# Graph network on one core: the node work placed between the edge quads

## Chip, core and metric

The kernel runs on one core of one Trainium2 chip. The metric is the device time of one execution in microseconds (us). Five engines run their own instruction streams and meet at semaphores: PE (TensorE, matrix products into PSUM), DVE (VectorE), ACT (ScalarE), POOL (GpSimd, which here issues the gathers) and SP (which here issues the other transfers).

## What is computed

Two graph layers over 6250 nodes of 160 features (64 scalars, 32 vectors of 3) and 200000 edges, sorted by destination. Everything is float32. Cut to what matters:

```
h = silu(edge_features @ W_fc1 / sqrt(NEF));  w = h @ W_fc2          # fc1, fc2: 12 (8) -> 100 (64) -> 192
e0, e1 = (x0 @ W_l1_0) * z, (x1 @ W_l1_1) * z                        # the table, 160 wide, a row per node
messages = products of w, e0[src], e1[src], edge_attr                # gathered rows
ns, nv = segment_sum(messages, dst)                                  # 448 sums for each node
out = sc(x) + lin2(ns, nv)           # layer 0: c_s * sc + c_x * lin2
out = cos(angle) * sc(x) + sin(angle) * lin2                         # layer 1, angle = 0.1 * lin3(ns) * z
x = layernorm(x + out)
```

Layer 0 has 12 edge features and 100 hidden units, layer 1 has 8 and 64. Layer 1's table is made from layer 0's output, so all of layer 0 must end before layer 1's first gather.

## The kernel before

Edges are worked on in quads: 4 tiles of 128 edges, 392 quads in each layer. For a quad k the stages are:

- POOL issues four indirect transfers, one for each tile, which gather 128 table rows each (`edge_pool`). Four quads of gather buffers exist, so POOL waits only for the messages of quad k-4.
- PE makes the hidden layer for two quads at a time (`fc1`), ACT applies silu (`hidden`), and PE makes the 192 weights of each edge (`fc2_mm`, four products of 192 columns).
- DVE writes the one-hot matrices (L719) and the four message products (L693 to L698) and signals `msg`.
- PE sums the messages of the quad into a window of 48 nodes (`sums`, L612: 16 products; the low half of PE's columns holds 256 columns of sums, the upper half 192), adds a carry from the quad before (L619), and signals `seg`. The sums of even and odd quads lie in two PSUM banks (`ps_acc[b]`).
- ACT copies the sums to `flush` (`evac`, L661) and SP stores the 48 rows to `acc` in memory (`sums_store`). Later windows overwrite the rows that they share; the carry makes the last write complete.

PE's order in a step is fc1 (even quads), fc2 of quad k+1, sums of quad k; before the sums it waits for `evac` of quad k-2, before the carry for that of quad k-1. ACT's order is `hidden(k + 2)`, then `evac(k - 1)`.

Around the edges stand the other phases, each closed by `phase_barrier`, at which all engines meet:

- setup: loads, the table of layer 0 (50 tiles, two products each: L466, L467), windows and checks of the destinations, weights, and zeros written over all of `acc` for layer 0 (`zero_rows`, ten transfers of 1120 KB);
- the node phase of each layer (`node_pe`, `node_act`, `node_dve`, `node_pool`): 50 tiles of 128 nodes in 10 chunks of 5. For each tile PE turns the 448 sums (four transposes, L888), DVE or ACT copies them (L950, L967), and PE makes six products (`lin`: L897, L898, L904); then residual, mean, square, root and scaling, and in layer 0 another turn and the table of layer 1 (L927, L928, L466, L467). In layer 1 DVE also works out sine and cosine in 21 dependent steps a chunk (L1072 to L1089). Layer 0's node phase also zeroes layer 1's `acc`.

## Time and profile before

| | us |
|---|---|
| median of 3 runs | 4459.38 |
| the runs | 4444.87, 4459.38, 4460.27 |
| the profiled execution, its own time | 4439.59 |
| its span, first to last instruction | 4437.4 |

Busy in that span: PE 3940.3 us (89%), its weight loads 2842.1 (64%), POOL 3012.2 (68%), DVE 2550.2 (57%), ACT 982.0 (22%). The sums of the prediction are made against the span. The stages follow each other at about 88, 2062, 2286 and 4260 us.

### The profile page before, as it was taken

The numbers are of one execution on the slowest core, as the hardware profiler recorded it, in microseconds if no ns is written. First come the engines' busy times: TensorE is split into PE (matmuls) and PEld (weight loads), VectorE is DVE, ScalarE is ACT, GpSimd is POOL, SyncE is SP. The second block draws the span as 40 slices with busy tenths as digits, with TensorE's granted clock in tenths as the row PEclk, the third lists the DMA queues.
The fourth block names the chain that finished last, engine by engine and source line by source line (L and its number), as shares of the span: only waits on it lengthen the run. The fifth ranks groups of instructions, "written<-read, shape, count | busy, mean of one in ns | idle before, by whom it ended". The sixth has DMA issues, their size and how long they took to land.

```text
span 4437.4 us, 120326 instructions
## 1 busy us (share of the span) xinstructions
PE 3940.3 (89%) x38160; PEld 2842.1 (64%) x38160; DVE 2550.2 (57%) x6979; ACT 982.0 (22%) x2681; POOL 3012.2 (68%) x3202
## 2 busy tenths in 40 slices
PE   7988888888888888887989889998998889998988
PEld 5666666666666666665766666666666666666666
DVE  2666666666666666664336666665666666666636
ACT  2222222222222222221332222222222222222224
POOL 2777777777777777773147777777777777777720
PEclk9999999999999999998989999999999999999989
DMA  7333333333333333335623333333333333333333
GB/s 247 89 88 87 88 88 87 88 88 88 87 88 88 88 87 87 88 88 151 207 74 87 85 86 86 86 86 86 87 86 86 86 86 86 86 86 86 86 97 108
DMA packets 307563, 425.89 MB, mean 96 GB/s; under 512 B 86898, under 2 KB 239318, under 8 KB 307390
## 3 DMA queue, kind: packets, MB, share of 16 engines
q0 software_dynamic: 155008, 273.49, 25.1%
q1 hardware_dynamic: 152048, 151.65, 11.1%
q8 instruction: 23, 0.38, 0.0%
q10 hardware_dynamic: 462, 0.19, 0.0%
q14 instruction: 22, 0.18, 0.0%
HBM read 318.23 MB, written 106.76 MB: 96 GB/s over the span
## 4 chain that ended last, share of the span: by engine, by line
POOL 54%; issue 31%; PE 11%; DMA 1%; POOLq 1%; DVE 0%; SPq 0%; ACT 0%; DVEq 0%; ACTq 0%
POOL work L565 54%; PE ps L904 3%; PE ps L888 1%; PE ps L467 1%; PE ps L466 1%; PE ps L898 1%; PE ps L897 1%; DMA work<-x_t 1%; PE ps L612 1%; PE ps L572 1%; POOLq L286 0%; DMA work<-table,work 0%; PE ps L593 0%; PE ps L927 0%; POOLq L209 0%
## 5 line engine op out<-in xcount | busy, mean ns | idle before, releaser
L565 POOL DMA_INDIRECT work<-table,work x3136 | 2965.3, 946 | 966.5 <-issue 954.4
L612 PE MATMUL ps<-work 128*48 128x96 f32 (+1 forms) x25088 | 1545.0, 267 | 413.3 <-DVE work L698 404.6
L612 PEld LDWEIGHTS ps<-work 128*48 128x48 f32 x25088 | 1365.6, 124 | 652.1 <-issue 570.2
L572 PEld LDWEIGHTS ps<-w2s,work 100*128 100x128 f32 (+1 forms) x6272 | 1001.0, 189 | 485.0 <-issue 480.1
L572 PE MATMUL ps<-w2s,work 100*128 100x192 f32 (+1 forms) x6272 | 1233.1, 338 | 1.3 <-ACT work L638 1.3
L719 DVE SCALAR_TENSOR_TENSOR work<-ps,dst_win,y_all 128x192 f32<-128x192 f32 x3136 | 1087.6, 408 | 181.2 <-PE ps L572 180.1
L693 DVE TENSOR_TENSOR work<-ps,work 128x256 f32<-128x256 f32 x784 | 332.7, 424 | 1376.4 <-DMA work<-table,work 1375.3
L638 ACT ACTIVATE work<-ps 100x512 f32<-100x512 f32 (+1 forms) x784 | 466.0, 595 | 2187.4 <-PE ps L593 1957.9
L661 ACT ACTIVATE work<-ps 128x256 f32<-128x256 f32 x784 | 296.1, 378 | 803.1 <-PE ps L619 796.2
L619 PE MATMUL ps<-work 112*1 112x256 f32 (+1 forms) x3128 | 464.7, 351 | 0.0
L593 PE MATMUL ps<-attr_sb,w1s 12*100 12x512 f32 (+1 forms) x1568 | 430.5, 625 | 18.7 <-DMA attr_sb<-attr 18.7
L694 DVE TENSOR_TENSOR work<-ps,work 128x384 f32<-128x384 f32 x784 | 428.9, 547 | 0.0
L698 DVE TENSOR_TENSOR work<-ps,work 128x384 f32<-128x384 f32 x784 | 428.4, 546 | 0.0
L696 DVE TENSOR_TENSOR work<-ps,work 128x256 f32<-128x256 f32 x784 | 324.6, 414 | 0.0
L593 PEld LDWEIGHTS ps<-attr_sb,w1s 12*100 12x100 f32 (+1 forms) x1568 | 87.9, 145 | 187.7 <-issue 187.7
L904 PE MATMUL ps<-lin2s,work 128*128 128x161 f32 (+3 forms) x800 | 153.7, 324 | 1.6 <-DVE work L950 0.9
L619 PEld LDWEIGHTS ps<-work 112*1 112x1 f32 x3128 | 72.1, 81 | 105.1 <-issue 4.5
L904 PEld LDWEIGHTS ps<-lin2s,work 128*128 128x128 f32 (+1 forms) x800 | 123.9, 198 | 20.4 <-issue 18.4
L1152 POOL DMA_DIRECT2D out<-work x10 | 8.7, 868 | 178.8 <-DVE work L1122 178.8
L648 ACT ACTIVATE work<-src_all 128x8 int32 (+1 forms) x392 | 81.4, 208 | 143.5 <-DMA work<-table,work 130.4
L1146 POOL DMA_DIRECT2D x_t<-work x10 | 5.7, 574 | 135.7 <-ACT work L1009 135.7
L888 PE MATMUL ps<-ident,work 128*128 128x128 f32 (+1 forms) x400 | 64.0, 294 | 25.4 <-DMA work<-x_t 25.4
(109 smaller groups left out, 920.7 us busy)
## 6 DMA issues: line engine op xcount, KB each, us to landing
work<-table,work POOLq DMA_INDIRECT x3136
acc<-work SPq DMA_DIRECT2D x784, 48.0 KB
acc<-work SPq DMA_DIRECT2D x784, 36.0 KB
acc<-zeros SPq DMA_DIRECT2D x20, 1120.0 KB, 7.2
work<-acc SPq DMA_DIRECT2D x20, 1120.0 KB, 5.4
attr_sb<-attr SPq DMA_DIRECT2D x394, 24.0 KB
table<-work POOLq DMA_DIRECT2D x20, 400.0 KB, 5.5
work<-x_t SPq DMA_DIRECT2D x30, 240.0 KB, 3.4
```

The costliest lines, as they stand in the source:

```text
L565: pool.indirect_dma_start(gath[:, GT * b + k, :], None, table[l], bass.IndirectOffsetOnAxis(ap=src_i[:, b, k:k + 1], axis=0)).then_inc(s.g ...
L572: ins = nc.tensor.matmul(ps_w[b][:, k, 0:WCOL], hid[0:L["hid"], b, k * P:(k + 1) * P], w2s[l][:, :], start=True, stop=True)
L593: nc.tensor.matmul(ps_hid[r][0:L["hid"], :], w1s[l][rows, :], attr[rows, b, :], start=True, stop=True).then_inc(s.fc1, 1)
L612: ins = nc.tensor.matmul(at[a], onehot[:, b, q, a * WIN:(a + 1) * WIN], m[a], start=q == 0 and a % 2 == 0, stop=end and a % 2 == 1, skip_g ...
L619: ins = nc.tensor.matmul(ps_acc[b][h * HALF:h * HALF + 1, 0:cols], carry[0:HALF + WIN, h, j:j + 1], flush[0:HALF + WIN, 1 - b, 0:cols], st ...
L638: return nc.scalar.activation(hid[0:L["hid"], b, :], ps_hid[b][0:L["hid"], :], ACT.Silu, scale=L["fc1_scale"])
L693: v.tensor_tensor(p0[:, :, 0:S0], w[:, :, 0:S0], h0, mult)
L694: v.tensor_tensor(p0[:, :, S0:FEAT].rearrange("p t (i u) -> p t i u", i=3), w[:, :, S0:BLK].unsqueeze(2).to_broadcast([P, QT, 3, V0]), h1, ...
L696: v.tensor_tensor(p1[:, :, 2:5:2, :], w[:, :, BLK:BLK + S0].rearrange("p t (a c) -> p t a c", c=V0), h0.rearrange("p t (a c) -> p t a c", ...
L698: return v.tensor_tensor(p1[:, :, 0:7:3, :], w[:, :, BLK + S0:WCOL].unsqueeze(2).to_broadcast([P, QT, 3, V0]), h1, mult)
L719: v.scalar_tensor_tensor(onehot[:, b, q, :].rearrange("p (a w) -> p a w", a=4), ps_iota[b].unsqueeze(1).to_broadcast([P, 4, WIN]), dst_win ...
L904: ins = nc.tensor.matmul(o[:, at:at + cols], mid_t[0:n_q, k, q * P:(q + 1) * P], lin2s[l][0:n_q, q, :], start=l == 1 and q == 0, stop=q == ...
```

## The change

- Both node phases go. The node work is placed between the last 175 quads of the same layer, in chunks of three tiles: a chunk every 12 quads, from quad 216 on (`quads`, `hook`). A hook is called after each step; step j of chunk c carries a small piece. What is left after the last quad (the end of chunk 14, chunks 15 and 16) runs alone (`chunks_left`). The schedule is only used when the destinations prove that each chunk's rows are final in time; these data satisfy it, so the edge path is taken.
- The quads number 391, the last with three tiles; nodes are worked on in 49 tiles.
- Node work gets one PSUM bank (`ps_node`, bank 7), so the sums have one bank (`ps_acc`, bank 6). PE now waits for `evac` of quad k-1 before the sums of quad k, and ACT does `evac` ahead of `hidden`. The carry products are 48 rows instead of 1.
- Zeroing of `acc` goes, apart from the last two tiles of 128 rows. Setup's table work is in 17 chunks of three tiles with four products each (`table_mm`).
- A node tile needs five products instead of six: the scalars of x are turned in the unused 64 columns.
- Layer 1's hidden units of two tiles stand in the upper 64 rows: fc1 writes two halves of PE's columns, fc2 reads two halves of its rows.
- The stores of the node work are issued by SP instead of POOL.

```diff
+CH = 3
+NC = -(-TILES // CH)
+STEPS = 12
+FIRST = 18
+LOOPED = 14
+LEFT = NQ - STEPS * (FIRST + LOOPED)
...
-        ps_acc = [ps[:, 6 + b, 0:LOW] for b in range(2)]
+        ps_acc = ps[:, 6, 0:LOW]
+        ps_node = ps[:, BANK, :]
         ps_iota = [ps[:, 2 + 2 * b, WCOL:WCOL + WIN] for b in range(2)]
...
+        def quads(eng, step, hook):
+
+            for j in range(QT):
+                step(0, j)
+            with eng.Fori(1, STEPS // QT * FIRST) as it:
+                for j in range(QT):
+                    step(it, j)
+
+            def steps_of(c, n):
+                for j in range(n):
+                    step((c + FIRST) * (STEPS // QT) + j // QT, j % QT)
+                    hook(c, j)
+            steps_of(0, STEPS)
+            with eng.Fori(1, LOOPED) as c:
+                steps_of(c, STEPS)
+            steps_of(LOOPED, LEFT)
...
-        def zero_rows(sp, l, ch):
-
-            sp.dma_start(acc[l].rearrange("(n p) m -> p n m", p=P)[:, bass.ds(ch * CH, CH), :],
-                         zeros[:, :].unsqueeze(1).to_broadcast([P, CH, ACC])).then_inc(zeroed[l], 16)
...
+        def table_mm(out, xa, xb, l, n):
+            for i in range(n):
+                nc.tensor.matmul(out[:, i * FEAT:i * FEAT + P], xa[:, i * P:(i + 1) * P], lin1a[l][:, :],
+                                 start=True, stop=True)
+            return nc.tensor.matmul(out[:, 0:n * FEAT].rearrange("p (i f) -> p i f", f=FEAT)[:, :, P:FEAT],
+                                    xb[0:n * V0, :], lin1b[l][0:n * V0, 0:n * V0], start=True, stop=True)
...
+        def fc1_mm(l, r, src):
+
+            rows = slice(r * V0, r * V0 + layers[l]["nef"])
+            w = w1s[l][rows, :]
+            if l == 0:
+                return nc.tensor.matmul(ps_hid[r][0:100, :], w, src[rows, :], start=True, stop=True)
+            for h in range(2):
+                ins = nc.tensor.matmul(ps_hid[r][h * HALF:(h + 1) * HALF, 0:2 * P], w,
+                                       src[rows, h * 2 * P:(h + 1) * 2 * P], start=True, stop=True)
+            return ins
...
+        def fc2_mm(l, b):
+            for q in (0, 1, 2, 3) if l == 0 else (0, 2, 1, 3):
+                rows, at = (slice(0, 100), q) if l == 0 else (slice(q // 2 * HALF, (q // 2 + 1) * HALF), q % 2)
+                ins = nc.tensor.matmul(ps_w[b][:, q, 0:WCOL], hid[rows, b, at * P:(at + 1) * P], w2s[l][rows, :],
                                        start=True, stop=True)
             return ins
...
+            def sums(it, j):
+
+                k, b = QT * it + j, j % 2
                 first = isinstance(k, int) and k == 0
-                wait(pe, s.evac, k - 1)
+                wait(pe, s.evac, k)
                 pe.wait_ge(s.msg, k + 1)
-                low, up = ps_acc[b][0:WIN, :], ps_acc[b][HALF:HALF + WIN, :]
-                at = (low[:, 0:FEAT], low[:, FEAT:LOW], up[:, 0:BLK], up[:, BLK:UP])
-                for q in range(QT):
-                    m, end = moving(b, q), first and q == QT - 1
-                    for a in (0, 2, 1, 3):
-                        ins = nc.tensor.matmul(at[a], onehot[:, b, q, a * WIN:(a + 1) * WIN], m[a],
-                                               start=q == 0 and a % 2 == 0, stop=end and a % 2 == 1,
-                                               skip_group_check=True)
+                n = tiles_in(it, j)
+                for q in range(n):
+                    end = first and q == n - 1
+                    for a, h, c, w, m in terms(b, q):
+                        ins = nc.tensor.matmul(ps_acc[h * HALF:h * HALF + WIN, c:c + w],
+                                               onehot[:, b, q, a * WIN:(a + 1) * WIN], m,
+                                               start=q == 0 and c == 0, stop=end, skip_group_check=True)
                 if not first:
-                    wait(pe, s.evac, k)
                     pe.wait_ge(s.carry, it + 1)
-                    for h, cols in enumerate((LOW, UP)):
...
+            def step(it, j):
+                k = QT * it + j
+                if not (isinstance(it, int) and k == 0):
+                    evac(k - 1, (j - 1) % 2)
+                if not (isinstance(it, int) and k + 2 >= NQ):
+                    hidden(k + 2, j % 2)
...
+            def loads(c, n):
+                wait(sp, s.turned, CH * c)
+                settle(sp)
+                sp.dma_start(mid[:, 0:n, 0:ACC], rows_of(acc[l], c, n)).then_inc(s.mid_in, 16)
+                cols = bass.ds(c * CH * P, n * P)
+                if l == 0:
+                    sp.dma_start(mid[:, 0:n, ACC:4 * P], t["x_rows"][:, bass.ds(c * CH, n), 0:S0]).then_inc(s.mid_in, 16)
+                    sp.dma_start(x_all[:, bass.ds(c * CH, n), :], t["x_rows"][:, bass.ds(c * CH, n), :]
+                                 ).then_inc(s.mid_in, 16)
+                    wait(sp, s.lin, CH * c)
                     settle(sp)
...
+            def turn(c, i):
                 if i == 0:
+                    pe.wait_ge(s.mid_in, IN_INC * (c + 1))
+                    wait(pe, s.tab if l == 0 else s.pre, c if l == 0 else CH * c)
+                else:
+                    pe.wait_ge(s.pre if l == 0 else s.lin_o, CH * c + i)
+                for q in range(4):
+                    ins = nc.tensor.transpose(ps_node[:, q * P:(q + 1) * P], mid[:, i, q * P:(q + 1) * P], ident[:, :])
+                ins.then_inc(s.turned, 1)
+
+            def lin(c, i):
+                pe.wait_ge(s.mid_t, CH * c + i + 1)
+                L = layers[l]
+                at, cols = L["at"], L["cols"]
+                nc.tensor.matmul(ps_node[:, 0:FEAT], xt_v[:, i * P:(i + 1) * P], scvs[l][:, :], start=True, stop=False,
+                                 skip_group_check=True)
+                for q in range(3):
+                    nc.tensor.matmul(ps_node[:, at:cols], mid_t[:, q * P:(q + 1) * P], lin2s[l][:, q, :],
+                                     start=False, stop=False, skip_group_check=True)
+                nc.tensor.matmul(ps_node[:, 0:cols], mid_t[:, 3 * P:4 * P], lin3s[l][:, :], start=False, stop=True,
+                                 skip_group_check=True).then_inc(s.lin, 1)
+
+            def xturn(c, n):
+                pe.wait_ge(s.x, c + 1)
+                for i in range(n):
+                    nc.tensor.transpose(ps_node[:, i * P:(i + 1) * P], xn_a[:, i, :], ident[:, :])
+                nc.tensor.transpose(ps_node[0:n * V0, 3 * P:4 * P], xn_f[:, CH * P:CH * P + n * V0], ident[:, :]).then_inc(s.xturn, 1)
+
+            def rows(c, n):
+                pe.wait_ge(s.xt, c + 1)
+                table_mm(ps_node, nx_a, nx_b, 1, n).then_inc(s.tab_mm, 1)
+
+            def hook(c, j):
+                n, n1 = tiles_of(c), tiles_of(c - 1)
+                if j < 2:
+                    if l == 0 and n1:
+                        (xturn, rows)[j](c - 1, n1)
+                elif (j - 2) // 2 < n:
+                    (turn, lin)[j % 2](c, (j - 2) // 2)
+            return hook
...
+            def mid_copy(c, i):
+                act.wait_ge(s.turned, CH * c + i + 1)
+                wait(act, s.lin, CH * c + i)
+                nc.scalar.activation(mid_t[:, :], ps_node, ACT.Copy).then_inc(s.mid_t, 1)
...
+            def hook(c, j):
+                n, n1 = tiles_of(c), tiles_of(c - 1)
+                if j in (2, 4, 6) and (j - 2) // 2 < n:
+                    mid_copy(c, (j - 2) // 2)
+                if l == 0:
+                    if n1 and j < 2:
+                        (xt_copy, tab_copy)[j](c - 1, n1)
+                    if n and j == 9:
+                        stats(c, n)
+                    elif n and j == 11:
+                        keep(c, n)
+                else:
+                    if j in (3, 5, 7) and (j - 3) // 2 < n:
+                        evac(c, (j - 3) // 2)
+                    if j >= 9 and j - 9 < n:
+                        back(c, j - 9, n)
+                    if n1 and j == 1:
+                        stats(c - 1, n1)
+            return hook
...
+            def hook(c, j):
+                n, n1 = tiles_of(c), tiles_of(c - 1)
                 if l == 0:
+                    if j in (4, 6, 8) and (j - 4) // 2 < n:
+                        residual(c, (j - 4) // 2)
+                    if n and j == 8:
+                        mean(c, n)
+                    elif n and j == 10:
+                        finish(c, n)
                 else:
```

On PE, in the loop of layer 0's edges, a step of the kernel before reads as follows (L572 is fc2, L612 the sums, L619 the carry; from the loop's second quad):

```order
L572 MATMUL ps<-w2s,work 128x192 [waits l0_msg,l0_hid]
L572 MATMUL ps<-w2s,work 128x192 x3
L612 MATMUL ps<-work 48x160 [waits l0_msg,l0_evac]
L612 MATMUL ps<-work 48x96 x3
L612 MATMUL ps<-work 48x160
L612 MATMUL ps<-work 48x96 x3
L612 MATMUL ps<-work 48x160
L612 MATMUL ps<-work 48x96 x3
L612 MATMUL ps<-work 48x160
L612 MATMUL ps<-work 48x96 x3
L619 MATMUL ps<-work 1x256 [waits l0_carry,l0_evac]
L619 MATMUL ps<-work 1x192
```

In the changed kernel's chunk loop the same place, at steps j = 2 and 3 of a chunk (L642 is fc2, L681 the sums, L687 the carry, L975 the turn, L982 to L987 `lin`):

```order
L687 MATMUL ps<-work 48x256 [waits l0_carry]
L687 MATMUL ps<-work 48x192
L970 ISA
L975 MATMUL ps<-ident,work 128x128 [waits l0_nt_tab,l0_mid_in]
L975 MATMUL ps<-ident,work 128x128 x3
L667 REGISTER_ALU
L642 MATMUL ps<-w2s,work 128x192 [waits l0_msg,l0_hid]
L642 MATMUL ps<-w2s,work 128x192 x3
L681 MATMUL ps<-work 48x160 [waits l0_msg,l0_evac]
L681 MATMUL ps<-work 48x96 x3
```

The turn of a node tile now stands between the carry of one quad and fc2 of the next, and the wait for `evac` has moved from the carry to the first of the sums.

On ACT, at steps 2 and 3 of the same chunk (L725 is `evac`, L636 silu, L1015 the copy of the turned sums):

```order
L725 ACTIVATE work<-ps 128x256 [waits l0_rows_out]
L718 REGISTER_ALU
L636 ACTIVATE work<-ps 100x512 [waits l0_fc2,l0_fc1]
L1013 ISA
L1015 ACTIVATE work<-ps 128x512 [waits l0_lin,l0_turned]
L239 REGISTER_ALU [waits l0_seg]
L725 ACTIVATE work<-ps 128x256 [waits l0_rows_out]
```

The copy of the turned sums now stands ahead of the next `evac`; both wait for work that PE does one after the other.

## Rows read from the trace of the kernel before

**Rows 1.** Stages: length, busy PE, PEld, DVE, ACT, POOL; clock, DMA share, GB/s.

```profile
0.00:88.30 88.30, 66.40 (x204) 50.49 (x204) 19.41 (x54) 21.60 (x54) 9.42 (x16) 1.00 0.85 290
2062.00:2286.00 224.00, 200.20 (x1100) 150.53 (x1100) 70.75 (x223) 67.23 (x264) 28.93 (x41) 0.89 0.53 176
2286.00:4245.00 1959.00, 1763.44 (x17956) 1261.15 (x17956) 1185.24 (x3127) 406.92 (x1075) 1481.65 (x1567) 0.98 0.34 86
4260.00:4437.40 177.40, 149.79 (x800) 114.39 (x800) 84.01 (x430) 72.05 (x211) 8.68 (x10) 0.86 0.35 112
```

**Rows 2.** Groups by line: busy us, mean ns, idle before by releaser.

```profile
L565 POOL DMA_INDIRECT work<-table,work x3136 | 2965.3, 946 | 966.5 <-issue 954.4 <-ACT work L648 12.1
```

**Rows 3.** Timeline: first and last gather of each layer.

```profile
88.34 1.02 POOL L565 DMA_INDIRECT work<-table,work  x1 [5.49 <-ACT work L648]
...
2047.33 0.95 POOL L565 DMA_INDIRECT work<-table,work  x1 [0.32 <-issue]
...
2285.96 1.02 POOL L565 DMA_INDIRECT work<-table,work  x1 [6.31 <-ACT work L648]
...
4245.08 0.95 POOL L565 DMA_INDIRECT work<-table,work  x1 [0.30 <-issue]
```

**Rows 4.** Waits by total, 600 to 1100 us: us, times, longest.

```profile
PE ps L612 <- DVE work L698: 53.7, 51, 1.2
```

**Rows 5.** Timeline, start of layer 0: fc2 and sums at first, fc2 two quads apart.

```profile
97.65 2.93 PE L572 MATMUL ps<-w2s,work 100*128 100x192 f32 x8
...
100.51 2.88 PE L612 MATMUL ps<-work 128*48 128x160 f32 x32
...
103.32 1.57 PE L572 MATMUL ps<-w2s,work 100*128 100x192 f32 x8
...
112.15 1.57 PE L572 MATMUL ps<-w2s,work 100*128 100x192 f32 x8
```

**Rows 6.** Timeline, layer 0's node phase: PE's weight loads for turn and lin.

```profile
2092.84 0.83 PEld L888 LDWEIGHTS ps<-ident,work 128*128 128x128 f32 x8 [0.17 <-issue]
...
2094.57 0.87 PEld L904 LDWEIGHTS ps<-lin2s,work 128*128 128x128 f32 x6
...
2095.61 0.29 PEld L904 LDWEIGHTS ps<-lin2s,work 64*128 64x128 f32 x2 [0.17 <-issue]
```

**Rows 7.** Timeline: one node tile at the start of that phase.

```profile
2079.76 1.11 PE L888 MATMUL ps<-ident,work 128*128 128x128 f32 x4
...
2085.00 0.38 DVE L1108 SCALAR_TENSOR_TENSOR work<-ps,z_all,x_all 128x160 f32<-128x160 f32 x1 [3.40 <-PE ps L904]
```

**Rows 8.** Groups by line and shape, small operations: busy us, mean ns.

```profile
L661 ACT ACTIVATE work<-ps 128x256 f32<-128x256 f32 x784 | 296.1, 378 | 803.1 <-PE ps L619 796.2 <-PE ps L612 2.8 <-issue 2.2
L967 ACT ACTIVATE work<-ps 128x512 f32<-128x512 f32 x50 | 29.5, 590 | 14.5 <-PE ps L888 13.9
L979 ACT ACTIVATE work<-work 128x160 f32<-128x160 f32 x100 | 41.6, 418 | 51.1 <-DVE work L1102 51.1
L1087 DVE SCALAR_TENSOR_TENSOR work<-work 128x10 f32<-128x10 f32 x80 | 13.6, 170 | 2.7
L991 ACT ACT_TABLE_LOAD x1 | 1.3, 1283 | 0.0
```

**Rows 9.** Setup: ten us of stages, bytes of the first 100 us, last copy.

```profile
40.00:50.00 10.00, 10.00 (x32) 7.73 (x32) 0.00 (x0) 2.87 (x9) 1.05 (x2) 1.00 0.78 259
...
DMA packets 13091, 26.40 MB, mean 264 GB/s; under 512 B 2034, under 2 KB 9942, under 8 KB 12958
...
80.96 0.40 ACT L493 ACTIVATE work<-ps,z_all 128x160 f32<-128x160 f32 x1 [0.89 <-PE ps L467]
```

**Rows 10.** The chain that ended last, between the layers: start, us, what.

```profile
2278.74 3.34 DMA table<-work
2282.25 2.52 POOLq L193
```

**Rows 11.** Queue of PE's instructions, 100 to 2000 us: packets, MB, share.

```profile
q8 instruction: 2, 0.03, 0.0%
```

1073 lines of the change are left out of this document (498 added, 575 removed).

## Prediction

> **What bounds the kernel now.** I read the stages first, then the gathers, then PE. The stages [rows 1] show four parts: setup (88.3 us), the edges of layer 0, a node phase (224 us in which POOL is busy 29), the edges of layer 1 (1959 us), and a node phase (177 us). In the edges POOL issues a gather in 0.946 us and idles 0.31 after it, released by nothing but its own issue [rows 2]. From the first gather of a layer to the last are 1567 steps: 1958.99 us in layer 0, 1959.12 in layer 1 [rows 3], 1.250 us each, so 5.00 us for a quad of four. That cadence is rigid: the reader should see that the 392 quads of a layer last 392 x 5.0 us whatever PE does, as long as PE needs less.
>
> PE needs nearly as much. In 500 us, 100 quads, it waits for DVE's messages 53.7 us in 51 waits [rows 4]: it is free 0.54 us a quad. Just after the start of layer 0, when gathers lie ready, fc2 starts at 103.32 and again, two quads on, at 112.15 [rows 5]: 8.83 us, 4.415 a quad when nothing holds PE. Its slack over 12 quads is 12 x (5.00 - 4.415) = 7.0 us.
>
> So the gathers bound the edges, and the phases around them add in full: 4437.4 = 88.3 + 1959.0 + 238.6 (last gather of layer 0 to first of layer 1) + 1959.1 + 192.3 [rows 3].
>
> **Setup.** PE makes the table at 32 matmul records in 10 us [rows 9]; a tile is four records, so 1.25 us, and 50 tiles take 63. The last copy starts at 80.96, the first gather 7.4 us later [rows 3, 9]. Weight loads take 7.73 / 32 = 0.24 us here [rows 9] against 0.87 / 6 = 0.145 in the node phase [rows 6], though the granted clock reads 1.00 in setup [rows 1]; I price setup by its own row. A chunk of the changed kernel is four products, eight loads, 2.0 us, and two switches between shapes, some 0.3: 2.3 x 16.3 = 38 us. Starting at about 10 us (more must be loaded first) and with the same 7.4 us behind it: first gather at 56. Bytes allow it: 26.4 MB in the first 100 us [rows 9] less 11.5 of zeros not written is 15 MB, 52 us at the 290 GB/s of that stage [rows 1]. I take 57: **-31 us**, between -23 and -38.
>
> **Fewer gathers.** 391 quads, the last of three tiles: five gathers fewer a layer, 10 x 1.25 = **-12.5 us**. POOL's program is otherwise the same.
>
> **Node work among layer 0's quads.** A turn is four loads of 0.83 / 8: 0.42 us. `lin` is five products of 2 x 0.145: 1.45. For a chunk: three of each 5.6, `xturn` 0.4, `rows` 1.1, four extra switches of shape at the 0.17 us that stands before such a load [rows 6], 0.7: 7.8 us. The work must also get past the single bank. The copy of the turned sums (0.59) stands ahead of `evac` (0.378) on ACT [rows 8]: from the turn's start 0.7 until ACT begins, 0.6, 0.4 and hops are 1.9 us, against 0.42 + 1.5 for turn and fc2 on PE. That just fits; I add 0.5 a chunk for it, 8.3 together. Where no hook stands, `evac` ends 0.6 us after `seg` while PE is in fc2 for 1.57 [rows 5]: the moved wait costs nothing there; without that cover it would cost 0.4 to 0.6 a quad, 350 us in all.
>
> 8.3 - 7.0 = 1.3 us a chunk is more than the slack. PE falls behind, POOL first runs ahead (four quads of buffers) and then waits for it: 13 x 1.3 = 17 us, 2 more in the last seven quads, 8 for waits at the loop's turn. Before, the last quads waited for late gathers; with PE behind, some 5 us of that vanish. **+22 us**, between 0 (all hooks inside the slack) and 75 (5 us a chunk).
>
> DVE has 1185 / 392 = 3.0 us of work a quad [rows 1] and gets 4.5 us a chunk more; SP issues five transfers at step 0, 1.18 MB. At the 176 GB/s of the node phase [rows 1], which shares with nothing, they need 6.7 us; PE asks for them about 11 us later. Next late, if they slip, is the turn at step 2, with fc2 and the sums queued behind it.
>
> **Layer 1's quads.** In place of 5.6 the chunk's turn and `lin` cost about 6.0 (the last product has 321 columns). fc1 and fc2 use halves of the array. By the row PE needs 4.415 x 12 + 6.7 + 0.7 = 60.4 us for 60.0: an overrun of at most 6 us. The Trainium skill, TensorEngine Tiling (Array Packing), Key Properties, says that different tiles can execute loads and matmuls in parallel; fc2's 1.57 would fall towards half, and the overrun would be nothing. No row of this kernel has row halves in turn, so this is unshown; I count 0. DVE's 21 dependent steps of 0.17 plus the hop [rows 8], 4.2 us at step 9, make the messages late by up to 3 us once a chunk; POOL does not feel it, being allowed four quads ahead.
>
> ACT loads a table before each square root and again before silu, 1.28 us each [rows 8], twice 14 times a layer. Evac of quad 8, silu, three squares (0.42), load and root end 4.1 us after `seg`, the next `seg` comes 4.4 us later: hidden, barely.
>
> **What is left after layer 0's last quad.** Before, the last gather was issued 14.7 us ahead of the node phase [rows 1, 3], some 3 of it for `evac` and stores: 11.7 to the end of the sums. Now, serial, since one bank serves all: the end of chunk 14 (lin 2.0, residual, mean, squares, table load, root, scaling 5.5, turn, copies and table 5.9) 13.5; chunk 15. Of its tiles each costs a turn 1.1, copy 0.6, lin 3.4 and residual 0.5, at the durations at the start of a node phase (turn 1.11; DVE idles 3.40 us for six products [rows 7]), with hops 5.8: 17.3; then 3.9 and 5.9; chunk 16 with one tile 10.5; store and landing 2.6: 53.7. From landing to the next first gather 3.9, as before (2278.74 + 3.34 = 2282.08 to 2285.96 [rows 3, 10]). 11.7 + 57.6 = 69 for 238.6: **-169.5 us**, 12 either way.
>
> **After layer 1's last quad.** 12 to the end of sums; lin, evac and the 21 steps 7.2; three times copy back and blend 4.4; chunk 15's tiles at 6.4 each 19; steps and blends 8.6; chunk 16 12; statistics between and after 4, store and end 4: 71 for 192.3. **-121 us**, 12 either way.
>
> **Sum.** -31 - 12.5 + 22 - 169.5 - 121 = -312: span 4125, own time 4127 where the profiled execution had 4439.6. The median of the runs before stands 19.8 above that; I add 13 of it, since one of the three runs was only 5 above: **4140**. About 0.5% (22 us) is what a measurement of this kernel can tell from no change.
>
> **Rivals.**
>
> *The hooks fit, setup is fast* (chance 0.14). PE's overrun is 0 and PE's rate in setup is that of the warm stage, 0.145 for 0.24, so bytes bound it at 45 to 50. For it: 0.54 us free a quad. Against it: 8.3 > 7.0. 4140 - 22 - 9 = 4109, with shorter ends 4095.
>
> *The hooks wait* (0.24). Node loads land late behind gathers and stores on SP's queue, or `evac` sits behind a copy that waits for PE. Each chunk then holds PE 3 to 6 us more: 14 x 3 to 6 = 42 to 84 us in layer 0, and as much in layer 1 if its slack is gone. For it: the copies and waits above fit only barely. 4180 to 4290.
>
> *The loop's turn* (0.05). Up to now the loop of four quads takes no instruction transfers, 2 packets in 1900 us [rows 11]; the nearest row to a stall is POOL's queue standing 2.52 us between the layers [rows 10]. The new loop body is three times as long and has hooks. If each of 26 turns cost 2.52 us on PE, 66 us: 4200. The Trainium skill, Runtime: NRT & Kernel Launch, Instruction fetch mechanics, says a taken branch to a target outside the current window forces a fetch before execution can go on.
>
> *Slower than before: PE stays at the lower clock in layer 1* (0.03). With fc1 and fc2 in halves PE is idle a third of the time; in layer 1 the granted clock already reads 0.98 [rows 1]. At the start of layer 0 fc2 took 2.93 us and the sums 2.88, against 1.57 and 1.9 soon after [rows 5]. Halved fc2 1.5, sums 2.9, carry 1.0, fc1 0.5: 5.9 us a quad against 5.0, 352 us over 391 quads: about 4490. It decides from 355 slow quads of 391, nine in ten. Against it: stretches of idleness would stay under 2 us.
>
> **How the numbers follow.** Likeliest 0.52: 4140, its own range 4112 to 4175. Below it 0.14, above it 0.24 + 0.05, slower 0.03, other 0.02. The range 4090 to 4215 leaves out the deep end of the second rival (0.10), the last two (0.05) and 0.04 below. Faster 0.96, within 0.5% 0.01, slower 0.03.
>
> **What would show it.** Right: first gather at 50 to 64; no zero transfers; gathers 1.25 us apart up to quad 216 of each layer and in all of layer 1, but with waits for DVE's messages in layer 0's last third; PE's weight loads dense there; 60 to 80 us from last gather to the next stage. Wrong: PE waiting for `evac`, or for node loads, at every chunk; gathers stretched in layer 1; a slow fc2; or ends twice as long, because every hop of the serial chain costs more than the rows say.

## Result and the profile after

| | before | after |
|---|---|---|
| median of the runs, us | 4458.62 (4444.87 to 4460.27, 4 runs) | 4086.40 (4085.12 to 4089.82, 4 runs) |
| profiled execution: own time, span | 4439.59, 4437.4 | 4086.9, 4085.1 |

The ratio is 0.9173, 95% interval 0.9154 to 0.9192: 8.3% faster. The prediction was 4140, between 4090 and 4215; the kernel is 54 us faster than that and lies 3.6 us below the range.

The stages after, with the cuts at the first and the last gather of each layer. The columns are those of [rows 1]: length, busy time of PE, PE's weight loads, DVE, ACT and POOL with their instructions, granted clock, DMA share, GB/s.

```profile
0.00:54.40 54.40, 25.57 (x136) 22.69 (x136) 20.57 (x65) 17.32 (x53) 13.49 (x23) 0.76 0.86 278
54.40:1144.00 1089.60, 957.99 (x9982) 716.60 (x9983) 658.80 (x1742) 227.49 (x599) 824.11 (x872) 0.99 0.32 88
1144.00:2009.00 865.00, 851.10 (x8663) 659.64 (x8661) 555.32 (x1572) 276.19 (x740) 652.52 (x691) 1.00 0.42 115
2009.00:2070.60 61.60, 36.89 (x222) 29.38 (x218) 13.00 (x51) 16.80 (x49) 0.98 (x2) 0.63 0.17 49
2070.60:3164.00 1093.40, 805.25 (x10446) 598.26 (x10448) 653.25 (x1746) 181.84 (x602) 827.12 (x875) 0.96 0.32 86
3164.00:4023.00 859.00, 740.60 (x8810) 553.82 (x8804) 606.48 (x1857) 239.24 (x724) 649.56 (x688) 0.95 0.39 106
4023.00:4085.00 62.00, 27.05 (x196) 19.80 (x192) 24.04 (x112) 15.28 (x40) 0.95 (x1) 0.71 0.15 42
```

DMA share is the mean busy share of the core's 16 DMA engines; it can read above 1. With node work in the stream (third line) PE is busy 98% of layer 0's last third, and in layer 1 (sixth line) 86%. The two ends are 61.6 and 62 us long, at a granted clock of 0.63 and 0.71 and with PE busy 60% and 44%: serial chains, not work. The gathers that bound each part, to be read against [rows 3] (start, us, engine, line):

```profile
54.44 1.02 POOL L614 DMA_INDIRECT work<-table,work  x1 [5.28 <-ACT work L712]
...
2009.34 0.95 POOL L614 DMA_INDIRECT work<-table,work  x1 [0.30 <-issue]
...
2070.61 0.95 POOL L614 DMA_INDIRECT work<-table,work  x1 [60.32 <-ACT work L712]
...
4023.12 0.95 POOL L614 DMA_INDIRECT work<-table,work  x1 [0.30 <-issue]
```

| term, us | predicted | measured |
|---|---|---|
| setup, first gather | -31 (57) | -33.9 (88.34 to 54.44) |
| ten fewer gathers | -12.5 | -12.5 |
| layer 0: what the gathers take beyond 1562 x 1.250 | +22 | +2.4 (2009.34 - 54.44 = 1954.90) |
| layer 0's last gather to layer 1's first | -169.5 (69) | -177.4 (61.3) |
| layer 1: beyond 1562 x 1.250 | 0 | 0.0 |
| layer 1's last gather to the end | -121 (71) | -130.4 (62.0) |
| sum, against the span 4437.4 | -312 | -352 |
| from the profiled execution to the median | +13 | -0.5 |

Measured terms are differences to the same spans of [rows 3]; the kernel before was itself 0.6 us beyond its 1.250 a step, which closes the sum. The largest single miss is layer 0's overrun, the time by which its gathers run beyond their own rhythm, so the next view is PE between the quads there. One chunk of the timeline, PE only: start, us, line, and idle time before it. L993/L994 is `xturn`, L525/L527 `rows`, L975 the turn, L982 to L987 `lin`, L628 fc1, L642 fc2, L681 the sums, L687 the carry.

```profile
1504.69 1.10 PE L628 MATMUL ps<-attr_sb,w1s 12*100 12x512 f32 x4
...
1514.80 1.10 PE L628 MATMUL ps<-attr_sb,w1s 12*100 12x512 f32 x4
...
1520.50 0.66 PE L975 MATMUL ps<-ident,work 128*128 128x128 f32 x4 [0.79 <-DMA work<-x_t]
...
1522.99 1.84 PE L681 MATMUL ps<-work 128*48 128x160 f32 x31 [0.53 <-DVE work L765]
...
1526.83 1.10 PE L628 MATMUL ps<-attr_sb,w1s 12*100 12x512 f32 x4
...
1537.44 1.10 PE L628 MATMUL ps<-attr_sb,w1s 12*100 12x512 f32 x4
...
1548.04 1.10 PE L628 MATMUL ps<-attr_sb,w1s 12*100 12x512 f32 x4
...
1556.00 0.36 PE L687 MATMUL ps<-work 112*48 112x192 f32 x1
1556.08 0.25 PE L681 MATMUL ps<-work 128*48 128x96 f32 x1
1556.16 0.60 PE L687 MATMUL ps<-work 112*48 112x256 f32 x3
1556.69 1.10 PE L628 MATMUL ps<-attr_sb,w1s 12*100 12x512 f32 x4
```

Fc1 stands once in two quads, so the distance between two of its rows is two quads and their hooks. Without a hook it is 1556.69 - 1548.04 = 8.65, 4.325 a quad; the prediction had 4.415 from [rows 5]. With a turn and a `lin` it is 10.60 and 10.61; with `xturn` and `rows` 10.11; the fourth, 12.03, contains waits of 0.79 and 0.53. So the hooks cost 1.46 + 2.06 + 1.96 + 1.95 = 7.4 us a chunk, and the slack is 12 x (5.00 - 4.325) = 8.1. The prediction had 8.3 and 7.0. Two errors of about 1 us, both to the same side, turned the sign: 0.7 us a chunk are left instead of 1.3 missing. The work also gets past the single bank without a wait: `evac` names no wait of PE in this part.

### The profile page after: what moved, and what is told of

It reads as the page before. It is cut to its first block, busy times and chain, and to the rows that moved or that the text cites. A ratio compares the mean times of both kernels' runs of the same rounds, so it can differ in the third digit from the quotient of the medians.

```text
span 4085.1 us, 119737 instructions
## 1 busy us (share of the span) xinstructions
PE 3444.5 (84%) x38436; PEld 2600.2 (64%) x38436; DVE 2531.5 (62%) x7140; ACT 974.2 (24%) x2805; POOL 2968.7 (73%) x3149
## 4 chain that ended last, share of the span: by engine, by line
POOL 39%; PE 26%; issue 24%; DMA 5%; DVE 4%; ACT 1%; POOLq 1%; SPq 0%; ACTq 0%; DVEq 0%
POOL work L614 39%; PE ps L681 10%; PE ps L642 5%; PE ps L687 3%; DMA work<-table,work 3%; PE ps L985 2%; PE ps L628 2%; PE ps L975 1%; DMA work<-x_t 1%; PE ps L982 1%; PE ps L987 1%; DMA table<-work 1%; DVE work L765 1%; DVE work L761 1%; PE ps L630 1%
## 5 line engine op out<-in xcount | busy, mean ns | idle before, releaser
L681 PE MATMUL ps<-work 128*48 128x96 f32 (+1 forms) x25008 | 1582.2, 271 | 536.1 <-DVE work L765 524.4
L681 PEld LDWEIGHTS ps<-work 128*48 128x48 f32 x25008 | 1391.0, 126 | 777.5 <-issue 605.6
L642 PEld LDWEIGHTS ps<-w2s,work 100*128 100x128 f32 (+1 forms) x6256 | 748.4, 189 | 358.7 <-issue 355.0
L642 PE MATMUL ps<-w2s,work 100*128 100x192 f32 (+1 forms) x6256 | 974.1, 345 | 1.1 <-ACT work L636 1.1
L760 DVE TENSOR_TENSOR work<-ps,work 128x256 f32<-128x256 f32 (+1 forms) x782 | 329.3, 421 | 929.4 <-DMA work<-table,work 929.1
L725 ACT ACTIVATE work<-ps 128x256 f32<-128x256 f32 x782 | 299.1, 382 | 2073.1 <-PE ps L687 2009.5
L687 PE MATMUL ps<-work 112*48 112x192 f32 (+1 forms) x3120 | 609.3, 371 | 0.0
L636 ACT ACTIVATE work<-ps 100x512 f32<-100x512 f32 (+1 forms) x782 | 382.4, 489 | 197.4 <-PE ps L628 172.4
L765 DVE TENSOR_TENSOR work<-ps,work 128x384 f32<-128x384 f32 (+1 forms) x782 | 428.6, 548 | 0.0
L761 DVE TENSOR_TENSOR work<-ps,work 128x384 f32<-128x384 f32 (+1 forms) x782 | 428.4, 548 | 0.0
L763 DVE TENSOR_TENSOR work<-ps,work 128x256 f32<-128x256 f32 (+1 forms) x782 | 324.6, 415 | 0.0
L687 PEld LDWEIGHTS ps<-work 112*48 112x48 f32 x3120 | 234.0, 126 | 0.0
L628 PE MATMUL ps<-attr_sb,w1s 12*100 12x512 f32 x782 | 218.5, 633 | 10.2 <-DMA attr_sb<-attr 10.2
L1015 ACT ACTIVATE work<-ps 128x512 f32<-128x512 f32 x98 | 58.5, 597 | 374.7 <-PE ps L975 358.6
L630 PE MATMUL ps<-attr_sb,w1s 8*64 8x256 f32 x1564 | 130.7, 403 | 5.7 <-DMA attr_sb<-attr 5.7
L985 PE MATMUL ps<-lin2s,work 128*128 128x160 f32 (+1 forms) x588 | 101.5, 310 | 0.0
L628 PEld LDWEIGHTS ps<-attr_sb,w1s 12*100 12x100 f32 x782 | 50.1, 161 | 74.4 <-issue 73.1
L975 PE MATMUL ps<-ident,work 128*128 128x128 f32 x392 | 67.9, 298 | 33.8 <-DVE work L1164 16.6
L975 PEld LDWEIGHTS ps<-ident,work 128*128 128x128 f32 x392 | 43.6, 147 | 76.9 <-issue 60.5
```

The costliest lines, as they stand in the source:

```text
L628: return nc.tensor.matmul(ps_hid[r][0:100, :], w, src[rows, :], start=True, stop=True)
L636: return nc.scalar.activation(hid[0:rows, b, 0:cols], ps_hid[b][0:rows, 0:cols], ACT.Silu, scale=layers[l]["fc1_scale"])
L642: ins = nc.tensor.matmul(ps_w[b][:, q, 0:WCOL], hid[rows, b, at * P:(at + 1) * P], w2s[l][rows, :], start=True, stop=True)
L681: ins = nc.tensor.matmul(ps_acc[h * HALF:h * HALF + WIN, c:c + w], onehot[:, b, q, a * WIN:(a + 1) * WIN], m, start=q == 0 and c == 0, sto ...
L687: ins = nc.tensor.matmul(ps_acc[h * HALF:h * HALF + WIN, 0:n], carry[0:HALF + WIN, h, j, :], flush[0:HALF + WIN, 1 - b, 0:n], start=False, ...
L725: nc.scalar.activation(flush[:, b, :], ps_acc, ACT.Copy).then_inc(s.evac, 1)
```

## Experiments

Pitch is the time from one gather to the next (in the views of PE: from one quad to the next). In turn_twice, lin_twice, carry_one_column and whole_rows_l1, which were measured on one chip, undisturbed gathers are 1.2529 to 1.2534 us apart (700 steps of layer 1 ahead of its node work), in all other kernels that take the edge path 1.2498 to 1.2513. So times from different chips are not compared. What I compare is the overrun: the time from a layer's first to its last gather, less 1562 times the kernel's own undisturbed pitch. In this measure the changed kernel's first profile has 2.6 us in layer 0 and 0.2 in layer 1. A second run of it gives its level.

**The changed kernel again.**

> The changed kernel as it is, for a comparison on the same chip. The first call's chip issued gathers 1.2530 us apart where the first profile of the changed kernel had 1.2499: 3126 gathers make 8 to 10 us of that. On such a chip 4094 to 4097; on one like the first, 4086.

4084.69 us (4083.41 to 4085.59), before 4439.48. Overrun 2.1 us in layer 0 and 0.0 in layer 1, ends of 60.7 and 60.9 us: the levels of the first profile.

### How much room the hooks have in layer 0

```
# turn_twice: transposes of a looped chunk's tile in layer 0, twice
-                for q in range(4):
+                for q in [0, 1, 2, 3] * (2 if l == 0 and not isinstance(c, int) else 1):
                     ins = nc.tensor.transpose(ps_node[:, q * P:(q + 1) * P], ...)

# lin_twice: all five products of such a tile, twice
+                for r in range(2 if l == 0 and not isinstance(c, int) else 1):
                     nc.tensor.matmul(ps_node[:, 0:FEAT], xt_v[...], scvs[l][:, :], start=True, ...)
                     ...

# carry_one_column
-  ins = nc.tensor.matmul(ps_acc[h * HALF:h * HALF + WIN, 0:n], carry[0:HALF + WIN, h, j, :],
+  ins = nc.tensor.matmul(ps_acc[h * HALF:h * HALF + 1, 0:n], carry[0:HALF + WIN, h, j, 0:1],
```

> In layer 0's 13 looped chunks the four transposes of a tile are issued twice (same result): 3 x 0.49 = 1.5 us of PE more a chunk. Theory A (0.76 us a chunk is free): 13 x (1.5 - 0.76) = +9 to +10 us. Theory B (PE is already over its slack by some tenths, as predicted, and its lag is hidden elsewhere): 13 x 1.5 = +19 us.

> In layer 0's 13 looped chunks the five products of a tile are issued twice (same result): 3 x 1.46 = 4.4 us of PE more a chunk. Theory A: 13 x (4.4 - 0.76) = +47 us, the gathers of layer 0's last third stretched, layer 1 untouched. Theory B: 13 x 4.4 = +57 us.

> The carry product's weights are one column wide again, as before the change. Theory A (the trace of the changed kernel: hooks cost PE 7.3 us a chunk, a slack of 12 x (5.00 - 4.325) = 8.1 us holds them; the pitch fell from 4.415 to 4.325 us because these weights are 48 wide): two quads without a hook take PE 8.83 us again, the sums group 1.95 for 1.87, the slack falls to 7.0, overrun 0.3 us a chunk, +2 to +6 us. Theory B (the pitch fell for another reason, the single bank or the order): pitch stays 4.325, time unchanged within 1 us.

| | time, us | layer 0's overrun, us | above the changed kernel's 2.1 |
|---|---|---|---|
| turn_twice | 4108.82 | 12.9 | 10.8 (theory A: 9 to 10, B: 19) |
| lin_twice | 4143.80 | 48.6 | 46.4 (A: 47, B: 57) |
| carry_one_column | 4101.76 | 9.0 | 6.8 (A: 2 to 6, B: 0) |

On that same chip whole_rows_l1, whose layer 0 is that of the changed kernel, has an overrun of 1.7 there, so the chip is not the reason for these differences. Theory A holds in the main: some 0.7 us a chunk were free, and from there on each us of PE work costs about a us. The totals alone are a loose test, since part of each arises at a few steps early on (below) and the third lies above theory A's range. The rate later in the layer is a better one. From quad 300 to 384, seven looped chunks, the gathers fall behind by 1.0, 3.6 and 0.5 us a chunk in the three kernels and by 0.0 in the changed one. The edits add 1.5, 4.4 and 1.1 us of PE work a chunk, so 0.5 to 0.8 of it is absorbed; theory B would have none absorbed.

The third also shows where the pitch of 4.415 went, in the timeline of PE at a place without a hook:

```profile
1503.37 1.10 PE L628 MATMUL ps<-attr_sb,w1s 12*100 12x512 f32 x4
...
1509.80 1.95 PE L681 MATMUL ps<-work 128*48 128x160 f32 x32
1511.67 0.59 PE L687 MATMUL ps<-work 112*1 112x256 f32 x4
1512.20 1.10 PE L628 MATMUL ps<-attr_sb,w1s 12*100 12x512 f32 x4
```

From 1503.37 to 1512.20 two quads take 8.83 us again, as in [rows 5]. With 48 columns of carry weights the carry products start before the sums are at their end (in the changed kernel a sums row, L681, stands between two of L687, at 1556.08), and a quad takes 0.09 us less. I had costed that line of the diff at nothing. On this chip the slack is larger by 12 x 0.003 x 4 = 0.14 us a chunk, so at the pitch of the changed kernel's own profiles the 6.8 us would be about 2 more.

### What layer 1's halves are worth

```
# whole_rows_l1: fc1 and fc2 of layer 1 in 64 rows for all four tiles
-            for q in (0, 1, 2, 3) if l == 0 else (0, 2, 1, 3):
-                rows, at = ... if l == 0 else (slice(q // 2 * HALF, (q // 2 + 1) * HALF), q % 2)
+            for q in (0, 1, 2, 3):
+                rows, at = slice(0, (100, HALF)[l]), q
# whole_rows_split_chain: that, and DVE's dependent steps in two pieces
-                    if n and j == 9:
-                        turns_of(c, n)
+                    if n and j in (8, 9):
+                        turns_of(c, n, j - 8)      # 9 steps, then 11
```

> Layer 1's fc1 and fc2 use 64 rows of the array for all four tiles, as before the change, no halves. fc2 goes from 0.92 to 1.57 us a quad, fc1 from 0.66 to 1.10 per two quads. Theory A (the halves only make slack that layer 1 does not need): PE needs 51.9 + 6.7 = 58.6 us of 60 a chunk, time unchanged within 2 us, the granted clock at 0.98 or more instead of 0.95. Theory B (the slack pays for the 3.95 us in which the messages are late behind DVE's sine chain, once a chunk): 58.6 + 3.9 = 62.5 us, +2.5 x 14 = +35 us.

> Layer 1 without halves, as in whole_rows_l1 (+61.5 us in layer 1's edges, 4.4 a chunk), and DVE's chain of 20 dependent steps cut in two, behind steps 8 and 9. Theory A (the 2 us in which PE waits for messages behind the chain let its clock fall, and the following 20 us at the lower clock cost 7 to 9 us): the waits stay under 1.5 us, the clock stays up, layer 1's overrun falls from 61.5 to 0 to 15 us. Theory B (PE is short of time without the halves, whatever DVE does): overrun 45 us or more.

The first took 4160.17 us; layer 1's overrun was 61.8, more than either theory had. The waits of PE in 3200 to 4000 us:

```profile
PE ps L681 <- DVE work L765: 25.8, 12, 2.3
PE ps L975 <- DMA work<-x1b_t: 5.8, 11, 0.9
```

The waits of PE are 31.6 us in some 12 chunks, 2.6 a chunk; the work itself needs 58.9 us of 60.1 (in the timeline two quads take 8.61, with a turn and a `lin` 11.04: 6 x 8.61 + 3 x 2.43), so the waits alone would make 1.4 us of overrun a chunk, and there are 61.8 / 14 = 4.4. The rest is in what follows the wait:

```profile
3404.51 1.56 PE L642 MATMUL ps<-w2s,work 64*128 64x192 f32 x8
3406.01 1.86 PE L681 MATMUL ps<-work 128*48 128x160 f32 x31
...
3416.74 3.46 PE L681 MATMUL ps<-work 128*48 128x160 f32 x31 [2.05 <-DVE work L765]
...
3421.15 2.92 PE L642 MATMUL ps<-w2s,work 64*128 64x192 f32 x8
...
3436.94 1.56 PE L642 MATMUL ps<-w2s,work 64*128 64x192 f32 x8
```

After 2.05 us of idleness sums take 3.46 for 1.86 and fc2 2.92 for 1.56, and this lasts for 20 us: PE is at the lower of its two levels, 1.2 GHz (granted clock 0.50 from 3416 to 3436 us). From the fc2 at 3421.15 to that at 3436.94 two quads take 15.8 us where 8.6 is usual. This is the longest such stretch between 3200 and 3999 us; of the twelve others none lasts 7 us. Together they show in the granted clock:

```profile
3200.00:4000.00 800.00, 766.43 (x7339) 574.98 (x7338) 526.60 (x1625) 240.72 (x629) 564.95 (x597) 0.95 0.38 98
```

At two levels of 1 and 0.5 a mean of 0.95 is 80 us at the lower one. The products take 1.9 times as long there (3.46 for 1.86, 2.92 for 1.56), so about half of it, 40 us, is time lost, 3.3 us a chunk. With the 2.6 of waits that makes 58.9 + 2.6 + 3.3 - 60.1 = 4.7, near the measured 4.4. With the chain cut in two the kernel took 4100.38 us, layer 1's overrun was 10.8, in the range of theory A, and the waits and the clock of the same stretch were:

```profile
PE ps L681 <- DVE work L765: 6.4, 15, 0.8
PE ps L975 <- DMA work<-x1b_t: 4.9, 12, 1.2
```

```profile
3200.00:4000.00 800.00, 788.48 (x7816) 592.51 (x7818) 561.07 (x1725) 257.19 (x671) 596.89 (x632) 0.99 0.38 104
```

The granted clock is 0.99 there. So of 61.8 us 51 hang on how long DVE's chain holds PE once a chunk: in part as the wait itself, in part, and for somewhat more, as the slow products behind it. In the changed kernel, with the halves, the same chain makes PE wait longer, and the slack of layer 1 (fc2 0.92 for 1.57) swallows both the wait and the slow products:

```profile
3332.39 3.16 PE L681 MATMUL ps<-work 128*48 128x160 f32 x31 [3.95 <-DVE work L765]
...
3336.34 0.92 PE L642 MATMUL ps<-w2s,work 64*128 64x192 f32 x8
3337.19 1.86 PE L681 MATMUL ps<-work 128*48 128x160 f32 x31
```

### Node loads and the rest of layer 0's overrun

```
# node_sums_twice: layer 0 loads each chunk's sums a second time, into a tile that nothing reads
                 sp.dma_start(mid[:, 0:n, 0:ACC], rows_of(acc[l], c, n)).then_inc(s.mid_in, 16)
+                if l == 0:
+                    sp.dma_start(spare[:, 0:n, 0:ACC], rows_of(acc[l], c, n)).then_inc(s.mid_in, 16)
```

> Each chunk of layer 0 loads its sums twice, the second time into a tile that nothing reads: 1.87 MB at step 0 instead of 1.18, no more work for PE. Theory A (the node loads hold back the gathers' landing: in the first chunk DVE waited 5.67 us for one, PE 3.8, and that is layer 0's overrun of 2.1): 0.69 MB at 311 GB/s is 2.2 us more, the first chunk's wait grows to 7 or 8 us and layer 0's overrun to 4 to 30 us, by whether later chunks hide theirs behind PE's lag. Theory B (the overrun is PE's own hooks): 2 us as before.

The turn's wait counts the second load too. The kernel took 4133.53 us; layer 0's overrun was 47.0. The waits of 1144 us to the end of layer 0, in this kernel and in the second run of the changed one (total, times, longest):

```profile
PE ps L978 <- DMA work<-x_t: 43.8, 14, 4.1
...
DVE work L761 <- DMA work<-table,work: 35.5, 16, 7.1
```

```profile
DVE work L760 <- DMA work<-table,work: 29.4, 18, 5.8
...
PE ps L975 <- DMA work<-x_t: 5.6, 10, 1.5
```

The gathers' longest wait grew as theory A had it, 5.8 to 7.1 us. But that is not what costs the 45 us: PE's turn waits for the loads themselves, 3.1 us in each of the 14 chunks for 0.4. Both theories missed this. It shows how near the second rival was: the changed kernel's node loads land just when the turn wants them, and 0.69 MB more a chunk are worth more than twice the overrun that I had predicted. Because the edit makes the turn wait for the extra load, it prices later loads and not how late those of the changed kernel are. In the changed kernel the first chunk's loads do hold a gather back. At 1148 to 1152 us the DMA moves 311 GB/s, and DVE waits:

```profile
1154.55 0.42 DVE L760 TENSOR_TENSOR work<-ps,work 128x256 f32<-128x256 f32 x1 [5.67 <-DMA work<-table,work]
```

PE waits 3.8 us behind it in that chunk, its next sums run at the lower clock (3.46 us for 1.84), and later chunks have less than 1 us each to regain it. That this lag is the overrun fits only in part. In the second run of the changed kernel the gathers are 0.4 us behind their pitch at quad 228, after the first chunk, and 2.0 at quad 240; from there on nothing is added. Most of it is one step, inside quad 236:

```profile
1234.99 0.95 POOL L614 DMA_INDIRECT work<-table,work  x1 [0.30 <-issue]
1237.82 0.94 POOL L614 DMA_INDIRECT work<-table,work  x1 [1.88 <-issue]
```

POOL waits there for nothing that the profile shows. The same step takes 2.99 us in turn_twice, lin_twice, carry_one_column and node_sums_twice, and one in quad 262 is nearly as long (2.99 in turn_twice, 2.95 in carry_one_column). Before the change, and in chunks_behind below, where no node work stands between the quads, both steps are 1.25 us and layer 0 has an overrun of 0.1 and 0.0. So the overrun comes with the node work; what the long step is stays open.

### What sets setup

```
# zeros_again
+                for ch in range(10):
+                    n = 5 if ch < 9 else 3
+                    sp.dma_start(acc[l]...[:, 5 * ch:5 * ch + n, :], zeros...).then_inc(zeroed[l], 16)
# late_y: in setup 16 tiles of y; the rest on ACT's queue after the table's stores; DVE waits after quad 3
-            sp.dma_start(y_all[:, :, :], t["y"]).then_inc(y_loaded, 16)
+            sp.dma_start(y_all[:, 0:4 * QT, :], t["y"][:, 0:4 * QT, :]).then_inc(y_loaded, 16)
```

> All 50 tiles of both sum tables are zeroed in setup again, as before the change: 2 x 11 MB... by the profile before, 11.5 MB of it ahead of the first gather. Theory A (bytes set the setup): 11 MB or more at some 380 GB/s: first gather 25 to 35 us later, at 80 to 90; no other stage moves. Theory B (the products set it, as predicted, at two thirds of the DMA's time): first gather under 15 us later.

> 3.1 of the 3.2 MB of y are loaded behind the table's stores, beside the first gathers. Theory A (setup is bound by bytes: the DMA share is 1.0 to 1.1 from 5 to 40 us): 3.1 MB less at some 380 GB/s, first gather 5 to 8 us earlier. Theory B (PE's table products set the setup, as predicted): first gather unchanged within 1 us.

With the zeros the first gather comes at 109.1 us, 54.7 later, and the kernel takes 4140.52 us; here both layers' zeros stand ahead of it, before the change only one's, so the size is above theory A's, and theory B is out. PE's work is the same in both:

```profile
0.00:86.00 86.00, 25.84 (x136) 23.08 (x136) 20.05 (x61) 16.48 (x50) 13.48 (x23) 0.67 1.02 349
```

PE is busy 26 us of 86, the DMA share is 1.02. With y late the first gather came at 47.6, 6.8 us earlier. The span of the profiled execution fell by 3.3 (4080.3 for 4083.6), the median by 1.1 (4083.59 for 4084.69, with runs from 4079.10 to 4091.49), so half of the 6.8 or less was kept. In the chain of that profile stands

```profile
46.99 8.90 DMA attr_sb<-attr
```

against 1.65 in the changed kernel: the first attributes landed behind y, PE started late, and POOL's first 860 steps took 3.5 us more. So bytes set the setup of the changed kernel, and the working by PE's weight loads (38 us of products) gave nearly the right number for the wrong reason.

### The place of the chunks, and shorter ends

```
# chunks_behind: no hook between quads, all 17 chunks behind the last one
# twelve_quads_earlier: FIRST = 17 for 18
# eight_quads_earlier
-FIRST = 18
+START = 208
+LEFT = NQ - START - STEPS * LOOPED        # 15: chunk 14 whole, three quads behind it
# shorter_ends_late_y: that, and the rest of y issued by ACT behind the first attributes
             hidden(0, 0)
+            if l == 0:
+                act.dma_start(y_all[:, 4 * QT:T, :], t["y"][:, 4 * QT:T, :]).then_inc(y_loaded, 16)
# loads_ahead: that, and chunk 15's loads of x ahead of the wait for the last stores
```

> The same chunks of three, all behind the last quad of their layer and none between quads. From the changed kernel's ends a chunk alone takes 24.7 us in layer 0 and 21.7 in layer 1 (the turn of one chunk to that of the next), and 14.6 of them move there: +14.6 x 46.4 = +677, less 2 us of overrun: 4760. If chunks of three were better by themselves (theory B: the gain comes from the new form of the node work, not from its place), the time stays below the 4440 of before.

4809.56 us. From the last gather of layer 0 to the first of layer 1 it is 430.8 us, and the end 413.5. The chunks in their new form, by themselves, are far slower than the two phases before (238.6 and 192.3), and 50 us slower than theory A had them. PE has the lower level of its clock nearly all the time in layer 0's node phase (granted 0.51 in the window below) and much of it in layer 1's (0.71). That the single bank makes the chunks serial is my reading of the code; no run here gives them a second one. The window inside layer 0's node phase:

```profile
2030.00:2440.00 410.00, 246.01 (x864) 196.84 (x864) 49.58 (x232) 96.46 (x285) 2.54 (x3) 0.51 0.21 60
```

So what the change gains between the layers and at the end (177 and 130 us) comes from the place, and more than all of it: 719 us against this form of the same work (spans of 4803.0 and 4083.6). Setup and the fewer gathers, 46 us, are gained here too.

> Each chunk stands 12 quads earlier, so chunk 14 is whole among the quads and its statistics, turn and table are no longer behind the last one. Theory A (the ends are one serial chain): -10 us in layer 0 (chunk 15's first turn starts at 22 us less 10 behind the last gather) and -12 us in layer 1, -22 in all, and nothing lost in the edges. Theory B (chunk 14's work was hidden beside the last quads and store landings): within 5 us of the changed kernel.

This kernel took 41114.77 us. The destinations are not evenly dense; at quad 372 the windows have reached row 5667 and chunk 14 needs all rows below 5760, so the program's own test sent it down the general path (one quad at a time, sums added in memory). It tells nothing on the ends. Eight quads earlier each chunk is final, the nearest with 28 rows to spare.

> Each chunk stands 8 quads earlier instead of 12 (a row of the graph that is not yet final no longer falls into a chunk), so chunk 14 is whole among the quads and three quads follow it. Theory A (the ends are one serial chain): layer 0's last gather to layer 1's first 61 to 50 us, and behind layer 1's last gather 61 to 49 us: -20 to -24 us, nothing lost in the edges. Theory B (chunk 14's rest was hidden beside the last stores): within 5 us of the changed kernel.

> The eight quads and, beside it, 3.1 MB of y loaded on ACT's queue behind the first attributes, which late_y let wait 8.9 us (1.65 without). Theory A (late_y's 7 us were given back by the attributes' wait alone): first gather at 47.5, layer 0's first 860 gathers in 1075.2 and not 1079 us, so -7 us beyond eight_quads_earlier. Theory B (3.1 MB beside the first gathers hold the gathers themselves back, wherever they are issued): no more than -3 us beyond it.

> shorter_ends_late_y, and the loads of chunk 15 that do not depend on the last quad (x's rows and its turned vectors) are issued before the wait for the last stores, the sums' load alone behind it. Theory A (in eight_quads_earlier the end of layer 0 went through the last stores, 3.4 us, SP's issues, 2.3 us, and chunk 15's loads, 4.2 us): 3 to 5 us less in layer 0's end, 59.4 to 55; 0 to 3 in layer 1's, 52 to 50; 4062 to 4066 for 4069. Theory B (PE's chain at the lower clock is the end): under 1 us.

| | median, us | ratio to before, 95% | first gather | between layers | end |
|---|---|---|---|---|---|
| changed kernel again | 4084.69 | 0.9197 (0.9181 to 0.9212) | 54.4 | 60.7 | 60.9 |
| eight_quads_earlier | 4077.24 | 0.9164 (0.9139 to 0.9190) | 53.6 | 59.4 | 52.0 |
| shorter_ends_late_y | 4068.98 | 0.9141 (0.9116 to 0.9167) | 48.0 | 60.2 | 54.4 |
| loads_ahead | 4069.20 | 0.9151 (0.9139 to 0.9164) | 48.5 | 61.4 | 52.4 |

The end got 9 us shorter, where theory A had 12, but the gap between the layers only 1.3, where it had 11. The chain that ended last in eight_quads_earlier, behind the last sums of layer 0:

```profile
2016.26 0.31 SPq L606
2016.76 3.39 DMA acc<-work
2020.38 0.32 SPq L606
...
2024.25 4.18 DMA work<-x_t
2028.47 1.13 PE ps L984 x4
```

Where chunk 14's end had stood there is now a wait for two stores in turn, SP's issues and chunk 15's loads, 12 us. In loads_ahead, which was to shorten that, SP stands before the last stores and reaches the loads of x no earlier; the sums' load behind them took 5.76 us. Its theory A failed, 0 of 3 to 5 us. The late y is worth 5 to 6 us once it is issued behind the attributes: first gather at 48.0 for 53.6, and the first 860 steps back to 1075.0 us. (The medians are 8.3 apart; a part of that is the pitch, 1.2513 in eight_quads_earlier and 1.2498 in shorter_ends_late_y, on one chip.) shorter_ends_late_y and loads_ahead, which cannot be told apart, are the fastest kernels here; the intervals of their ratios lie below that of the changed kernel's second run.

## Why the prediction was wrong, by its own steps

- **What bounds the kernel** held: from [rows 3] the gathers' stream kept 1.250 us a step in both layers (1.2515 over layer 0, 1.2500 over layer 1), and the phases around it were what there was to win.
- **Setup**: -31 predicted, -33.9 measured. The number holds, the reason does not, so that it holds is luck. PE was busy 25.6 us of 54.4; bytes set it (zeros_again, late_y). The working by bytes that stood beside it as a mere check, 15 MB and 52 us, was the one that applied.
- **Layer 0's overrun, the step that failed.** "8.3 - 7.0 = 1.3 us a chunk is more than the slack." The runs showed 7.4 against 8.1, and an overrun of 2.1 to 2.6 for 22. Of the two terms the slack was read at a pitch that the change itself lowers by 0.09 us a quad (carry_one_column). The hooks were 0.9 cheaper, of which 0.5 is the allowance for the single bank that never showed; the other 0.4 is worked out, not tested: turns, `lin`, `xturn` and `rows` without their switches of shape were put at 7.1 and are 7.4 with them, so the switches are nearer 0.3 than 0.7. The 8 us for the loop's turn did not appear either.
- **The ends**: 69 and 71 predicted, 61.3 and 62.0 measured, both inside their bounds. In layer 0 a tile alone takes 5.3 us, not 5.8, and chunk 15 as a whole 24.7 for 27.1. The turns of its first two tiles and of chunk 16's, in the chain that ended last:

```profile
2032.13 1.10 PE ps L975 x4
...
2037.43 1.13 PE ps L975 x4
...
2056.81 1.10 PE ps L975 x4
```

- **From the profiled execution to the median**, +13: wrong. The changed kernel's profiled execution lies 0.5 above its median. The 13 us came from the scatter of the runs before, which did not carry over to this kernel.
- **Layer 1**: the overrun of 0 held, but its safety was closer than I wrote. "6 us at most" without the halves was 61.8. The halves are the part of the change that keeps layer 1 on its gathers. The Trainium skill, TensorEngine Tiling (Array Packing), Key Properties, says that tiles of the array can load and multiply in parallel; the trace agrees, with 0.92 us for fc2 in halves against 1.56 in one half.
- **Rivals.** What happened is nearest to the first, the hooks fit (0.14): 4109, with shorter ends 4095. Its overrun of 0 is right to 2 or 3 us, but its setup by bytes (45 to 50) came at 54.4. Less the 13 for the median its 4095 is 4082, 4 below the measured time. The second, waits, is real at the turn (0.4 us a chunk) and becomes 3.1 us with 0.69 MB more (node_sums_twice). The loop's turn cost nothing that a profile shows: the queue of PE's instructions moved 36 packets in the whole execution, and from 1144 us to the end of layer 0's edges PE's waits name DVE's messages and the node loads alone, but for one of 0.3 us. The Trainium skill, Runtime: NRT & Kernel Launch, Instruction fetch mechanics, says that a taken branch out of the current window stops execution for a fetch; no run here shows such a stop by itself. The nearest thing is the long step in quad 236, in which an instruction transfer of 8 KB starts on a queue other than PE's (at 1236.1 in the second run); in the like step in quad 262 of turn_twice there is none. The slower clock in layer 1 did come, after DVE's chain in each chunk, but for a few us at a time (0.95 over that part, and 0.96 already ahead of the node work); it needed the whole rows of whole_rows_l1 to reach the gathers.

The three misses of the sum (19 for the overrun, 17 for the ends, 13 for the median) and the 3 of setup all have one sign. Each term that had a bound kept it, but the range ended at 4090, 50 below the forecast, and the misses together make the 54.

## What to carry to other kernels

When a term is the difference of two numbers near to each other (work put in against slack), read both at the changed form, and give the case of the other sign a chance near one half. Work placed in the shadow of a rigid stream is free up to the slack and costs in full beyond it; price then what is next to it: the landing of its loads, and any wait on the engine with the least slack, which cost more than its own length here. The form of the work can get worse, here 844 us for the two node phases alone where the old form took 431, and the placing still wins.
